# Projections of a cross-attention block as three float16 passes, with the opening order of every engine laid out anew

### What is the reference?

```python
x = x + attn(_layernorm(x), ctx_1024, W_attn, b_attn, W_proj, b_proj)
x = x + ffn(_layernorm(x), W_fc, ln_w, ln_b, W_proj2)

def attn(x, ext_mem, W_attn, b_attn, W_proj, b_proj):      # 16 heads of 16
    q, k, v = split(x @ W_attn + b_attn, 3, axis=2)        # (2,1024,256) @ (256,768), float32
    k = concatenate([to_heads(ext_mem), to_heads(k)], axis=2)
    v = concatenate([to_heads(ext_mem), to_heads(v)], axis=2)
    att = einsum('bhtd,bhsd->bhts', q, k) / sqrt(16)
    att = softmax(where(context_or_causal, att, -inf), axis=-1)
    return (att @ v) @ W_proj + b_proj                     # heads joined again

def ffn(x, W_fc, ln_w, ln_b, W_proj2):                     # 256 -> 1024 -> 256, ternary weights
    h = layernorm(gelu(x @ ternary(W_fc).T), ln_w, ln_b)
    return h @ ternary(W_proj2).T
```

### What does the change do?

The turned chunk `xkT` and the weights `wqk` and `wv` are kept as two float16 parts, a high one and a remainder, and each product becomes three float16 passes (high by high, and the two mixed ones). The value weights get a scale of their own, computed from a norm, which ScalarE takes out again when it evicts the values. High parts are made by ScalarE and remainders by VectorE. ScalarE takes over the query weights' scaling and one cast of the maxima's split. The opening orders change: the first value tiles go ahead of turning chunk 1, `normalise_tokens`, `absolute_sums` and `token_statistics` are moved among the other items, and the last chunk's statistics are divided into three pieces.

```diff
-        wqk = sb("wqk", [P, KD, 2 * KD, P])
+        wqk = sb("wqk", [P, NP, KD, 2 * KD, P], F16)
+        wv_parts = sb("wv_parts", [P, NP, KD, D], F16)
...
             def queries_keys(n, m):
                 first = MEM + n % CB * CH
+                if n == 0 and m % KD == 0:
+                    pe.wait_ge((wq_high, wk_high)[m // KD], KD)
+                    pe.wait_ge(w_low, KD * (m // KD + 1))
...
-                for k in range(KD):
-                    ins = pe.matmul(QK[m % 2], wqk[:, k, m, :], xkT[:, k, first:first + CH],
-                                    start=(k == 0), stop=(k == KD - 1))
+                for part, x_part in ((0, 0), (1, 0), (0, 1)):
+                    if m == 0 and x_part == 1:
+                        pe.wait_ge(x_low, KD * n + KD)
+                    for k in range(KD):
+                        ins = pe.matmul(QK[m % 2], wqk[:, part, k, m, :], xkT[:, x_part, k, first:first + CH],
+                                        start=(part == x_part == k == 0), stop=(x_part == 1 and k == KD - 1))
...
-                    for k in range(KD):
-                        ins = pe.matmul(value_bank(b, j)[0:rows, :], xkT[:, k, j * P:j * P + rows], wv[:, k, :],
-                                        start=(k == 0), stop=(k == KD - 1))
+                    for x_part, part in ((0, 0), (0, 1), (1, 0)):
+                        for k in range(KD):
+                            ins = pe.matmul(value_bank(b, j)[0:rows, :], xkT[:, x_part, k, j * P:j * P + rows],
+                                            wv_parts[:, part, k, :], start=(part == x_part == k == 0),
+                                            stop=(x_part == 1 and k == KD - 1))
...
+            def low_weights(a, high):
+
+                dve.wait_ge(scale_ready, 1)
+                for k in range(KD):
+                    dve.wait_ge(high, k + 1)
+                    for m in range(a * KD, (a + 1) * KD):
+                        ins = dve.scalar_tensor_tensor(wqk[:, 1, k, m, :].rearrange("p (q h) -> p q h", h=HG),
...
+            def low_turned(n):
+
+                first = MEM + n % CB * CH
+                for k in range(KD):
+                    dve.wait_ge(xT_evac, KD * n + k + 1)
+                    dve.tensor_tensor(xkT[:, 1, k, first:first + CH], XT[:, k, :], xkT[:, 0, k, first:first + CH],
+                                      ALU.subtract).then_inc(x_low, 1)
...
             token_statistics(0)
             operand_norm()
             normalise_first()
+            low_weights(0, wq_high)
+            low_turned(0)
             operand_scales()
+            low_weights(1, wk_high)
+            value_norm()
+            context_low()
+            low_part(0, 0)
+            low_part(0, 1)
+            low_values()
+            low_part(0, 2)
             token_statistics(1)
-            context_low()
-            for m in range(2 * KD):
-                low_part(0, m)
+            low_part(0, 3)
+            low_turned(1)
+            low_part(1, 0)
             token_statistics(2)
-            low_part(1, 0)
...
                 if kind == "qk":
                     low_part(*what)
+                    if what == [1, 2]:
+                        token_tiles(3, range(TT // 2))
                     if what == [1, 3]:
-                        token_statistics(3)
+                        token_tiles(3, range(TT // 2, TT))
+                elif kind == "turn":
+                    low_turned(*what)
                 elif kind == "gam":
                     thresholds()
+                    token_moments(3)
...
             act.wait_ge(scale_ready, 1)
-            for k in range(KD):
-                act.activation(wqk[:, k, KD:2 * KD, :].rearrange("p m (q h) -> p m q h", h=HG),
...
+            high_weights(0, wq_high)
             turned_chunk(0)
+            high_weights(1, wk_high)
...
             first_part(0, 0)
+            first_part(0, 1)
+            act.wait_ge(wv_ready, 1)
+            act.activation(wv_parts[:, 0, :, :], wv[:, :, :], ACT.Copy, scale=wv_scale[:, 1:2]).then_inc(wv_high, 1)
+            for m in range(2, 2 * KD):
+                first_part(0, m)
+            value_tiles(0, range(2))
             normalise_tokens(1)
-            for m in range(1, 2 * KD):
-                first_part(0, m)
+            value_tiles(0, range(2, EARLY))
             turned_chunk(1)
-            value_tiles(0, range(EARLY))
+            first_part(1, 0)
             absolute_sums(0)
-            first_part(1, 0)
-            absolute_sums(1)
...
             weight_norms()
             turn_chunk(0)
             for m in range(2 * KD):
                 queries_keys(0, m)
+            pe.wait_ge(wv_low, 2)
+            pe.wait_ge(xk_clear, NP)
+            values(0, range(EARLY))
             turn_chunk(1)
-            pe.wait_ge(vw_ld, 16)
-            pe.wait_ge(xk_clear, 1)
-            values(0, range(EARLY))
             queries_keys(1, 0)
```

More of the change, by code:

```diff
@@ L105 @@
 LATE = 5
-SCALED = KD + 3
+SCALED = 3
 EARLY = LATE - 1
@@ L174, in build @@
         nhalf = sb("nhalf", [P, TT])
-        wqk = sb("wqk", [P, KD, 2 * KD, P])
+        wqk = sb("wqk", [P, NP, KD, 2 * KD, P], F16)
         wv = sb("wv", [P, KD, D])
+        wv_parts = sb("wv_parts", [P, NP, KD, D], F16)
+        wv_scale = sb("wv_scale", [P, 3])
         wpr = sb("wpr", [P, KD, D])
@@ L218, in build @@
         wsq = words[2].bitcast(BF16)[:, 2 * KD * 2 * D:3 * KD * 2 * D].rearrange("p (k n) -> p k n", k=KD)
+        wv_sq = words[2].bitcast(BF16)[:, 3 * KD * 2 * D:3 * KD * 2 * D + KD * D].rearrange("p (k n) -> p k n", k=KD)
         tern_a = words[2].bitcast(F16)[:, 0:HJ * D]
@@ L226, in build @@
         xn = sb("xn", [P, TT, D])
-        xkT = sb("xkT", [P, KD, S])
+        xkT_words = sb("xkT", [P, KD * S])
+        xkT = xkT_words[:, :].bitcast(F16).rearrange("p (a k s) -> p a k s", a=NP, k=KD)
         stats = sb("stats", [P, TT, 6])
@@ L255, in build @@
         rwide = room(stq_words, 2 * KD * CH, (KD, CH))
-        xkT_words = xkT[:, :, :].rearrange("p k s -> p (k s)")
         xb = [x_a[:, :, :], room(xkT_words, 0, (TT, D)), room(xkT_words, TT * D, (TT, D)), room(stq_words, 3 * KD * CH, (TT, D))]
@@ L301, in build @@
         norm_ready, scale_ready, scaled = sem("norm_ready"), sem("scale_ready"), sem("scaled")
-        ctx_st, scaled_k = sems("ctx_st", B), sem("scaled_k")
+        split_high, wq_high, wk_high, w_low = sem("split_high"), sem("wq_high"), sem("wk_high"), sem("w_low")
+        wv_ready, wv_high, wv_low, x_low = sem("wv_ready"), sem("wv_high"), sem("wv_low"), sem("x_low")
+        ctx_st, v_norm = sems("ctx_st", B), sem("v_norm")
         shift_ready, shift_ld = sem("shift_ready"), sems("shift_ld", B)
@@ L340, in build @@
         NORM = ps[:, 4, :]
+        NORMV = ps[:, 5, 0:D]
         CC = ps[:, 7, :].rearrange("p (a d) -> p a d", d=D)
@@ L575, in _ @@
             pool.memset(ones_b[:, :], 1.0).then_inc(const_ready, 1)
-            pool.memset(xkT[:, :, 0:MEM], 0.0).then_inc(xk_clear, 1)
+            for part in range(NP):
+                pool.memset(xkT[:, part, :, 0:MEM], 0.0).then_inc(xk_clear, 1)
             pool.memset(stq_words[:, 0:GB * T], 0.0).then_inc(cleared[0], 1)
@@ L618, in _ @@
             pool.memset(shift_row[:, :], SHIFT).then_inc(shift_ready, 1)
+            pool.wait_ge(v_norm, 1)
+            pool.tensor_tensor(wv_scale[:, 1:2], wv_scale[:, 0:1], nhalf[:, 0:1], ALU.pow).then_inc(wv_ready, 1)
             token_deviations(1)
@@ L784, in turned_chunk @@
                 for k in range(KD):
-                    act.activation(xkT[:, k, first:first + CH], XT[:, k, :], ACT.Copy).then_inc(xT_evac, 1)
+                    act.activation(xkT[:, 0, k, first:first + CH], XT[:, k, :], ACT.Copy).then_inc(xT_evac, 1)
             def first_part(n, m):
@@ L797, in value_tiles @@
                     act.activation(vst[b][0:rows, j, :, 0:HD],
-                                   value_bank(b, j)[0:rows, :].rearrange("p (h d) -> p h d", d=HD), ACT.Copy)\
+                                   value_bank(b, j)[0:rows, :].rearrange("p (h d) -> p h d", d=HD), ACT.Copy,
+                                   scale=wv_scale[0:rows, 2:3])\
                         .then_inc(v_ready, 1)
@@ L831, in _, with high_weights @@
             act.activation(wsq, wraw, ACT.Square).then_inc(squared, 1)
+            act.wait_ge(vw_ld, 16)
+            act.activation(wv_sq, wv[:, :, :], ACT.Square).then_inc(squared, 1)
+            def high_weights(a, signal):
+                for k in range(KD):
+                    act.activation(wqk[:, 0, k, a * KD:(a + 1) * KD, :].rearrange("p m (q h) -> p m q h", h=HG),
+                                   wraw[:, k, a * D:(a + 1) * D].rearrange("p (m h q) -> p m q h", m=KD, h=HG), ACT.Copy,
+                                   scale=scales[:, a:a + 1]).then_inc(signal, 1)
             act.wait_ge(scale_ready, 1)
-            for k in range(KD):
```

(72 more changed lines are left out.)

### Where does the old version spend its time?

One profiled execution on the slowest core, in us unless ns is written; L12 is line 12 of the kernel. 1 busy time (PEld: TensorE's weight loads), 2 busy tenths in 40 slices (PEclk: granted clock), 3 DMA queues, 4 the chain that ended last, 5 costly groups with the idle time before them and its releaser, 6 DMA issues.

```text
span 444.0 us, 8300 instructions
## 1 busy us (share of the span) xinstructions
PE 372.8 (84%) x2540; PEld 151.7 (34%) x2540; DVE 340.5 (77%) x1171; ACT 302.9 (68%) x440; POOL 174.4 (39%) x285
## 2 busy tenths in 40 slices
PE   1796899988599998998999988989968884898993
PEld 0352534532122222222222222222322353676662
DVE  5637476887499999989999999999162454997996
ACT  2465343376378888887788788888738791669990
POOL 6632998016626226136253271361553400211011
PEclk9999899968699999999999999999978996999998
DMA  7453222300000001000033010030130023110111
GB/s 268 167 194 132 67 79 76 132 1 21 6 1 27 25 2 49 3 26 27 0 108 134 1 33 32 24 121 1 36 111 1 24 62 92 50 48 1 48 49 47
DMA packets 23630, 25.80 MB, mean 58 GB/s; under 512 B 5114, under 2 KB 18785, under 8 KB 23458
## 3 DMA queue, kind: packets, MB, share of 16 engines
q1 hardware_dynamic: 22736, 25.01, 17.1%
q10 hardware_dynamic: 850, 0.27, 0.3%
HBM read 12.05 MB, written 6.42 MB: 42 GB/s over the span
## 4 chain that ended last, share of the span: by engine, by line
PE 57%; DVE 18%; issue 9%; ACT 7%; DMA 5%; POOL 3%; SPq 1%; DVEq 0%; ACTq 0%; POOLq 0%
PE ps L1428 16%; PE ps L1479 13%; DVE junk L1085 10%; PE ps L1342 5%; PE ps L1496 5%; PE ps L1455 4%; PE ps L1357 4%; PE ps L1570 3%; PE ps L1581 3%; DVE mpart L1085 2%; DMA stq<-r_scr 2%; DMA ctx_t<-in_ctx 1%; ACT probs L911 1%; PE ps L1330 1%; POOL w2t L689 1%
## 5 line engine op out<-in xcount | busy, mean ns | idle before, releaser
L1085 DVE CUSTOM_DVE_ANT_0 junk<-ps,window 128x512 bf16<-128x512 f32 (+3 forms) x448 | 219.7, 544 | 31.1 <-PE ps L1428 28.5
L911 ACT ACTIVATE probs<-ps,scales 128x1024 f32<-128x1024 f32 (+4 forms) x224 | 186.6, 882 | 52.4 <-PE ps L1496 51.4
L1428 PE MATMUL ps<-stk,stq 64*128 64x512 f16 (+3 forms) x448 | 121.0, 336 | 24.5 <-DVE mpart L1085 18.4
L742 POOL TENSOR_SCALAR_AFFINE_SELECT probs<-probs 128x256 f32<-128x256 f32 (+3 forms) x160 | 58.3, 369 | 142.1 <-ACT probs L911 140.4
L1496 PE MATMUL ps<-stq,stk 64*128 64x512 f16 (+4 forms) x448 | 99.0, 336 | 3.9 <-ACT probs L911 3.8
L1479 PE MATMUL ps<-probs,vst 128*17 128x512 f32 (+5 forms) x896 | 94.2, 494 | 0.0
L1428 PEld LDWEIGHTS ps<-stk,stq 64*128 64x128 f16 x448 | 35.5, 94 | 155.6 <-DVE mpart L1085 143.0
L1085 DVE DVE_READ_ACCUMULATOR2_ANT mpart<- 128x1 f32 x448 | 37.1, 83 | 0.2 <-issue 0.2
L1342 PE MATMUL ps<-xkT,wqk 128*128 128x512 f32 x64 | 33.4, 653 | 2.4 <-ACT xkT L785 2.1
L1570 PE MATMUL ps<-vst,fcT 128*128 128x512 f16 x128 | 32.4, 379 | 2.8 <-ACT stk L925 1.7
L1455 PE MATMUL ps<-wpr,stq 128*128 128x256 f32 x64 | 21.0, 479 | 13.0 <-DVE stq L1133 7.5
(11 more groups left out here) (183 smaller groups left out, 406.2 us busy)
## 6 DMA issues: line engine op xcount, KB each, us to landing
y_scr<-ystage SPq DMA_DIRECT2D x16, 256.0 KB, 2.0
stq<-parts SPq DMA_DIRECT2D x24, 128.0 KB, 2.1
stk<-parts SPq DMA_DIRECT2D x24, 128.0 KB, 2.1
stq<-y_scr SPq DMA_DIRECT2D x8, 256.0 KB
stq<-r_scr SPq DMA_DIRECT2D x8, 256.0 KB
out<-stk SPq DMA_DIRECT2D x8, 256.0 KB, 2.2
x_a<-in_x SPq DMA_DIRECT2D x3, 512.0 KB, 3.6
wT<-in_x SPq DMA_DIRECT2D x2, 512.0 KB, 5.4
```

The source lines that it names most:

```text
L742: pool.affine_select(out=part, in_=part, compare_op=ALU.is_ge, fill=0.0, base=tok + a + MEM - P * j, pattern=[[0, 2], [1, dw]], channel_mu ...
L911: act.activation(probs[(NS * g + s) % PB][0:rows, 2 * k:2 * k + 2, 0:w], SC[k][0:rows, :, 0:w], ACT.Exp, scale=scales[0:rows, 3:4]).then_i ...
L1085: dve.tensor_tensor_reduce(junk[local % MXB][:, 0:w], MX[local % MXB][:, 0:w], window[:, start:start + w], 1.0 / SHIFT, LOWEST, ALU.add, A ...
L1428: pe.matmul(MX[local % MXB][:, 0:w], stq[rows, G, h // 2, qi * P:(qi + 1) * P], stk[rows, G, h // 2, key:key + w], start=True, stop=True). ...
```

### How fast was the old version?

| | before |
|---|---|
| median of three runs | 444.22 us |
| profiled execution, its own time | 445.92 us |
| span in the trace | 444.0 us |
| PE busy | 372.8 us (84%) |
| DVE busy | 340.5 us (77%) |
| ACT busy | 302.9 us (68%) |
| POOL busy | 174.4 us (39%) |
| mean granted TensorE clock | 0.954 |

### What happened to the run time?

The edit saved 1.1% of the run time.

The changed kernel takes 438.39 us (median of 20 runs, 436.34 to 443.83) against 444.23 us (20 runs). The ratio is 0.989 with a 95% interval of 0.9863 to 0.9917, so 1.1% or about 4.9 us less; the medians lie 5.8 us apart.

What follows compares the result with a forecast made beforehand. The prediction took TensorE as the limit up to the end of group 0's maximum pass, with VectorE becoming the limit in query and key turns. 9 + 2.5 - 4 = 7.5 us less gave 436.7 us, range 431 to 442.

Steps and rivals of the forecast that it cites:

- shorter products inside the pass: Group 0's maximum pass: 11 query or key blocks and 14 value tiles, about 0.5 us less per block or tile pair, 9 us.
- stall at chunk 3's statistics: Near 41 to 44 us, TensorE waits for VectorE's statistics of chunk 3; dividing them saves 2 to 3 us.
- VectorE's share: Turned remainders of chunks 2 and 3 add 3 us; VectorE then bounds query and key turns; 4 us given back.
- opening: Ahead of the pass: chunk 0's float16 passes save about 2 us, but weight remainders, value scaling and chunk 1's normalisation cancel it.

### Why was the prediction right, and which of its terms were not?

The forecast was 436.7 us, 7.5 us less; measured were 438.4 us and 4.9 to 5.8 us less. The direction and the stage were right: the gain is made by the end of the pass that finds the row maxima of group 0, whose last reduction comes at 87.33 instead of 92.61 us. The size came near by luck, since two wrong terms have opposite signs. Read from one trace of each kernel up to that reduction, by subtraction, so as an estimate:

| | forecast, us | traces, us |
|---|---|---|
| shorter products inside the pass | 9 less | 9.1 less |
| stall at chunk 3's statistics | 2.5 less | 2.8 less |
| VectorE's share | 4 more | 2.2 more |
| opening | nothing | 4.4 more |
| sum | 7.5 less | 5.3 less |

A block is below one 128-column block of query or key weights multiplied with a chunk of 512 tokens, a value tile is 128 tokens times the value weights. The forecast counted 14 full value tiles in the pass; 12 are full and two have 77 rows, but these got shorter by half as much (0.78 instead of 1.02 us), so the 9 us stand.

**Main cause.** The time falls because TensorE's projections are shorter. A block of 512 columns takes 1.41 us in three float16 passes and 1.92 us in float32, two value tiles 1.42 and 1.92 us. With everything else of the change kept but the products put back to float32, the kernel took 449.91 us instead of 438.52 us. By the ratios to the kernel before (1.0133 and 0.9903) the products bring 2.3%, about 10 us, net of all the work on the other engines that they need. The same number shows the second cause: the new order alone costs 1.3%, 5.9 us, and eats more than half of it. Both figures may hold some 2 us of a wait that depends on the moment, that of the split (below).

**Products, forecast 9 us: right.** The forecast put three float16 passes at three quarters of a float32 product. Three quarters of 1.92 us is 1.44 us, and 1.41 us was measured. Between the float32 and the float16 kernel of the same order the last reduction of group 0's maximum pass comes at 97.01 and at 87.33 us, 9.7 us apart; about 2 us of that is a longer stall in the former (below). The Trainium skill, "FP8 and Floating Point Precision", TensorE Precision Notes, says that true float32 takes "4 passes through PE array"; the ratio of 1.41 us for three float16 passes to 1.92 us, 0.73, agrees.

**VectorE gives 4 us back: about half, and hardly for the reason that carried most of it.** The forecast charged 3 us for four remainder operations of chunks 2 and 3, and the rest because VectorE would become the limit in those turns of the pass (one projection and two maxima each) that have an eviction on VectorE. With the four operations left out the kernel took 439.26 us (ratio 0.9899 against 0.9903), and the stretch from chunk 2's first product to the end of the pass 33.8 instead of 34.0 us. They lie mostly in VectorE's idle time; the forecast took the sum of VectorE's work for the time of a turn, but four times 0.75 us were not paid. That the run shows all of their price is not certain: 0.6 us was won ahead of the split and mostly lost at it, where GpSimd sets the end in both kernels. The other reason is real. The same stretch took 38.1 us before the change, so 4.1 us more, while its eight blocks and its value tiles are 6.3 us shorter by the rows; 2.2 us of the products don't arrive. Over half of that is lost by the value tiles behind the split (10.5 instead of 11.3 us, with four blocks that are 2.0 us shorter; a wait of 0.6 us for GpSimd is part of it), and 1.0 us behind them, where VectorE is full in the turns of chunk 3. Its timeline in the changed kernel:

```profile
73.27 0.75 DVE L1093 SCALAR_TENSOR_TENSOR parts<-ps,bqk,parts 128x512 f16<-128x512 f32 x1 [0.28 <-ACT parts L800]
73.94 0.68 DVE L1162 CUSTOM_DVE_ANT_0 junk<-ps,window 128x512 bf16<-128x512 f32 x1
74.54 0.08 DVE L1162 DVE_READ_ACCUMULATOR2_ANT mpart<- 128x1 f32 x1
74.54 0.69 DVE L1162 CUSTOM_DVE_ANT_0 junk<-ps,window 128x512 bf16<-128x512 f32 x1
75.15 0.08 DVE L1162 DVE_READ_ACCUMULATOR2_ANT mpart<- 128x1 f32 x1
75.16 0.75 DVE L1093 SCALAR_TENSOR_TENSOR parts<-ps,bqk,parts 128x512 f16<-128x512 f32 x1
```

An eviction and two maxima follow each other without a pause, 1.89 us in all, and TensorE starts a group of products every 1.88 to 2.06 us there (at 69.16, 71.04, 72.94 and 75.00 us), where a block and its two maximum matmuls need about 1.7 us (1.41 and 0.25 to 0.32). No run takes this limit away.

**Statistics of chunk 3 divided, forecast 2 to 3 us won: right in size, but only read from traces.** From the third block of chunk 1 to chunk 2's first product it is 14.0 instead of 19.1 us, 5.0 us less, of which shorter products are 2.3 us. Of the other 2.8 us about half is a shorter wait ahead of the first value tiles in the pass, and half the tiles behind it. Before the change the chain had there

```profile
41.90 1.32 DVE stats L978 x4
...
44.76 3.45 PE ps L1357 x8
```

with a granted clock of 0.82 from 44.76 us to chunk 2's first product; now the same two tiles take 1.47 us and the clock is 1.00. No run puts back the undivided statistics alone.

**The opening brings "nothing net": wrong, and the largest error.** The third block of chunk 1 starts at 39.33 instead of 35.46 us, 3.9 us late in spite of chunk 0's shorter products; with float32 products it is 4.4 us. Three things add up. Chunk 1 is normalised later: its first product starts 1.3 us late (2.2 us in float32). This first block takes 2.73 us instead of 1.88 us, at a lower clock, 0.8 us more. And chunk 2's statistics stand behind the first eviction of chunk 1, where TensorE waits for the first reduction: moved ahead of chunk 1's remainder, into idle time, they let the first reduction start 2.2 us and that block 1.8 us earlier. The second block's 0.5 us, which the forecast counted among its 9, is lost here too, hence 4.4 us. The forecast spoke of a late chunk 1 but took it as paid by chunk 0's 2 us, and did not follow where chunk 2's statistics went. The clock falls behind TensorE's waits for chunk 1: here are PE's columns by stretch, before and changed (after the colon: width, then busy us and count of PE, PEld, DVE, ACT and POOL, PEclk, DMA share, GB/s).

Before:

```profile
32.00:40.00 8.00, 7.42 (x20) 2.49 (x18) 5.21 (x15) 6.69 (x11) 3.50 (x2) 1.00 0.46 156
```

Changed:

```profile
32.00:40.00 8.00, 5.87 (x20) 1.77 (x21) 5.08 (x18) 5.05 (x6) 1.57 (x3) 0.81 0.39 133
```

From 27.5 to 32 us TensorE waits 1.29 us for the normalisation, turns the chunk (1.82 us) and waits 1.34 us for its eviction. Behind that the mean granted clock is 0.81: the first block of chunk 1 takes 2.73 us instead of 1.41, about the lower of the two levels, 1.2 GHz. Where TensorE had only one such wait ahead of it, of 1.27 us, in the kernel with the earlier statistics of chunk 1, this block took 1.46 us. The waits alone don't tell what the clock does: the third block of chunk 1 took 1.42 us behind a wait of 2.13 us in the changed kernel, and 2.69 us behind one of 1.81 us in the kernel without the remainders.

**The split, not in the forecast: from 0.6 us less to over 1.6 us more.** The maxima are split into a cast and a remainder of 128x16 elements. Before the change both stood on VectorE behind one another:

```profile
59.12 1.25 DVE L1103 CAST mparts<-negm 128x16 f16<-128x16 f32 x1
60.41 0.17 DVE L1105 TENSOR_TENSOR mparts<-negm,mparts 128x16 f16<-128x16 f32 x1
```

The cast ended with an operation of GpSimd (56.28 + 4.06 = 60.34 us), so the place was not free: 1.42 us in all. The change gave the cast to ScalarE and moved the remainder behind the next reductions. There it takes 0.78 us in one execution, which is less than the two before, and 3.01 us in the slowest. In the slowest execution, the timeline of VectorE:

```profile
64.02 3.01 DVE L1180 TENSOR_TENSOR mparts<-negm,mparts 128x16 f16<-128x16 f32 x1
66.95 0.36 DVE L1162 CUSTOM_DVE_ANT_0 junk<-ps,window 128x205 bf16<-128x205 f32 x1
```

of GpSimd:

```profile
59.12 4.07 POOL L606 TENSOR_TENSOR probs<-probs 128x2048 f16<-128x2048 f16 x1
63.29 5.44 POOL L603 TENSOR_SCALAR probs<-probs,gam 128x2048 f16<-128x2048 f32 x1
```

and of TensorE:

```profile
67.37 0.35 PE L1513 MATMUL ps<-stk,stq 64*128 64x205 f16 x1 [2.84 <-DVE mpart L1162]
67.66 2.74 PE L1437 MATMUL ps<-wv_parts,xkT 128*128 128x256 f16 x12
```

In the other execution GpSimd, by its timeline, is still at its 4.06 us operation:

```profile
59.23 4.06 POOL L606 TENSOR_TENSOR probs<-probs 128x2048 f16<-128x2048 f16 x1
```

and the remainder, started at 62.54 us, ends with it, at 63.3 us. Starting 1.5 us later, in the slowest execution it meets the next GpSimd operation instead, TensorE waits 2.84 us, and the next two value tiles take 2.74 instead of 1.42 us. Of the 5.5 us between the two passes' ends (92.83 and 87.33 us), 1.5 us were there before the split (at chunk 2's first product, 54.82 and 53.34 us; the two pairs of value tiles ahead of it took 2.37 and 1.89 us instead of 1.47 and 1.42), and 4.0 us come from here. It is not a matter of this execution only: in the kernel with the new order and float32 products the remainder took 2.73 us. With the split put back where it was, cast and remainder took 0.47 and 0.17 us and the kernel 437.62 us, with an interval that overlaps the changed kernel's.

**What stays open.** The parts of the order's 5.9 us are read from traces. No run separates them in time: neither the moved statistics (ratio 0.988, 0.9819 to 0.9942) nor the split (0.9859, 0.983 to 0.9889) differs from the changed kernel (0.9903, 0.9867 to 0.9939) beyond the intervals. The attempt to normalise chunk 1 earlier made TensorE turn it 1.3 us later, so what an earlier chunk 1 is worth wasn't measured. That the changed kernel's runs above 441 us (10 of 30) are those with the long stall is not shown. Its two traced executions fit, 443.83 us with 3.01 us and 437.67 us with 0.78 us, and so do those of the kernel that normalises chunk 1 earlier (442.51 us with 3.01 us), of the one without the remainders (438.66 us with 1.07 us) and of the one with the statistics moved (435.9 us with 0.77 us). But in both executions with 3.01 us value tiles ahead of the split ran at the lower clock as well, and with the split put back one of six runs still took 445.83 us.

### What carries over to other kernels?

Where one engine's matmuls end every wait of a stage, a cut in passes brings a block to what the rows say, here three quarters of the float32 time, until the next engine is full: here VectorE needed 1.89 us in a turn and TensorE 1.7, and a third of the gain behind chunk 2's first product was lost. Extra work on that engine costs nothing while it lies in idle time; ask turn by turn, not by the sum. Price a new order of the opening apart from the arithmetic that it comes with, item by item: a 2 us job that stands between an eviction and the first consumer of the next stage holds that stage up by its whole length; a few operations earlier, in idle time, it gave 1.8 us back there, and 1.0 us at the end of the pass. A tiny VectorE operation on SBUF tensors, 0.17 us alone, is not cheap beside long GpSimd operations (0.8 to 3 us here); look at what GpSimd does at that moment, in the old place too.

### What did the runs show of the hardware?

The remainder of the split, 128x16 with both inputs in SBUF, took 0.17 us when no GpSimd operation was running as it started, and waited for GpSimd in the six traces where one was. Beside GpSimd's `TENSOR_TENSOR` it waited until that one's end: 62.54 + 0.78 = 63.32 us, the operation 59.23 + 4.06 = 63.29 us; without the remainders of chunks 2 and 3, 63.84 + 1.07 = 64.91 us and 60.83 + 4.05 = 64.88 us; with the statistics moved, 61.52 + 0.77 = 62.29 us and 58.20 + 4.06 = 62.26 us. Beside GpSimd's `TENSOR_SCALAR` of 5.44 us it was let through 3.74 us after that one's start: 64.02 + 3.01 = 67.03 us behind a start at 63.29 us; in the float32 order 66.58 + 2.73 = 69.31 us behind 65.56 us (3.75 us); with chunk 1 normalised earlier 63.33 + 3.01 = 66.34 us behind 62.60 us. The cast, with one input in SBUF, ended with the GpSimd operation in both traces that have it on VectorE: before the change at 60.37 us, a `TENSOR_TENSOR` at 60.34 us; with the split put back at 58.33 + 0.47 = 58.80 us, a `TENSOR_SCALAR` at 53.33 + 5.45 = 58.78 us.

The Trainium skill, "SBUF — State Buffer", Who interferes with whom, says that a VectorE instruction with two SBUF inputs "contends with a GpSimd instruction that reads SBUF", and its Terms say that the pair of ports that the two engines share is "held for the full instruction". The pairs with `TENSOR_TENSOR` agree. In those with `TENSOR_SCALAR` the recorded span of GpSimd's operation is 1.7 us longer than the remainder's wait: either the lock is let go earlier, or the span on record ends later than the reading. Which of the two it is stays open.
